# A four-layer graph network: the last chunk's width, one set of stores, and the query buffers of the attention

**Profile.** One profiled execution on the slowest core, in us unless ns is written; L12 is line 12 of the kernel. 1 busy time (PEld: TensorE's weight loads), 2 busy tenths in 40 slices (PEclk: granted clock), 3 DMA queues, 4 the chain that ended last, 5 costly groups with the idle time before them and its releaser, 6 DMA issues. The chain is left out here.

```text
span 2252.7 us, 40377 instructions
## 1 busy us (share of the span) xinstructions
PE 2001.0 (89%) x13171; PEld 980.8 (44%) x13172; DVE 1747.2 (78%) x2466; ACT 1487.4 (66%) x2155; POOL 473.2 (21%) x488
## 2 busy tenths in 40 slices
PE   4888888998599999999989798888888896999998
PEld 3555554666355555555532222222222221454545
DVE  7999994898477777777779999999999997542222
ACT  4998884665587788888878787878878785100000
POOL 3554452111011111111110202049202011310000
PEclk9999999999799999999989999999999999999999
DMA  0000002566600000000044444444444442100000
GB/s 23 0 0 0 0 0 81 174 233 227 176 8 12 8 12 8 12 9 11 8 109 117 113 120 113 121 113 117 113 117 113 117 113 68 28 1 1 1 10 20
DMA packets 278738, 147.76 MB, mean 66 GB/s; under 512 B 175251, under 2 KB 274345, under 8 KB 278594
## 3 DMA queue, kind: packets, MB, share of 16 engines
q1 hardware_dynamic: 276108, 144.60, 23.0%
q10 hardware_dynamic: 2486, 1.26, 0.2%
HBM read 103.40 MB, written 42.38 MB: 65 GB/s over the span
## 5 line engine op out<-in xcount | busy, mean ns | idle before, releaser
L1675 DVE SCALAR_TENSOR_TENSOR counts<-counts,att_a 128x1792 f32<-128x1792 f32 x263 | 530.6, 2063 | 24.6 <-ACT counts L1646 24.6
L1646 ACT ACTIVATE counts<-ps 128x896 f32<-128x896 f32 x526 | 453.8, 915 | 107.2 <-PE ps L1573 106.1
L1573 PE MATMUL ps<-att_q,att_k 99*128 99x448 bf16 x1400 | 337.2, 365 | 27.2 <-issue 24.6
L1582 PE MATMUL ps<-counts,att_v 128*32 128x448 f32 x2104 | 258.0, 563 | 40.9 <-DVE counts L1675 12.2
L499 ACT ACTIVATE counts<-ps 128x899 f32 x261 | 246.6, 945 | 42.3 <-PE ps L446 41.4
L1573 PEld LDWEIGHTS ps<-att_q,att_k 99*128 99x128 bf16 x1400 | 110.1, 99 | 355.9 <-issue 166.4
L1427 DVE CUSTOM_DVE_ANT_1 counts<-ps,counts 128x768 f32<-128x768 f32 (+1 forms) x200 | 194.9, 974 | 77.1 <-ACT counts L1393 71.7
L1427 DVE CUSTOM_DVE_ANT_0 max_rise<-ps,max_rise 128x768 f32<-128x768 f32 (+1 forms) x200 | 194.8, 974 | 75.0 <-ACT max_rise L1393 64.8
L619 PE MATMUL ps<-counts 128*128 128x512 bf16 (+1 forms) x1050 | 207.7, 359 | 18.4 <-DVE counts L687 18.4
L638 ACT ACTIVATE ch_aggt<-ps 128x512 f32<-128x512 f32 (+1 forms) x21 | 11.6, 552 | 300.1 <-PE ps L619 300.1
L442 PE MATMUL ps<-hot 128*128 128x192 bf16 (+1 forms) x523 | 159.0, 322 | 56.5 <-ACT hot L502 47.3
(11 more groups left out here) (235 smaller groups left out, 3227.8 us busy)
## 6 DMA issues: line engine op xcount, KB each, us to landing
att_k<-keys SPq DMA_DIRECT2D x175, 198.0 KB
att_v<-values SPq DMA_DIRECT2D x175, 128.0 KB
counts_turned<-counts SPq DMA_DIRECT2D x25, 784.0 KB, 4.9
att_a<-counts_turned SPq DMA_DIRECT2D x175, 112.0 KB
max_q<-queries SPq DMA_DIRECT2D x25, 192.0 KB, 3.0
att_q<-queries SPq DMA_DIRECT2D x24, 173.2 KB
queries<-fl_cuts SPq DMA_DIRECT2D x24, 128.0 KB
keys<-fl_cuts SPq DMA_DIRECT2D x24, 128.0 KB
```

Source lines behind the costliest of these rows:

```text
L1573: last = nc.tensor.matmul(m.bank[2 * (n % NS) + z][:, 0:CW], k[i][:, 2 * h + z, :], q[:, 2 * h + z, :], start=True, stop=True)
L1582: last = nc.tensor.matmul(m.bank[2 * NS + d % 2][VW * z:VW * (z + 1), 0:CW], vv[d // 2 % DG][:, head, :], quad[(2 * SB * c + d) % NQ][:, z ...
L1646: nc.scalar.activation(e[n % NE][:, :, :], m.ps[:, 2 * (n % NS):2 * (n % NS) + 2, 0:CW], ACT.Exp).then_inc(exped, 1)
L1675: v.scalar_tensor_tensor(w, w, FINITE, a[i % DG][:, :].unsqueeze(1).to_broadcast([P, 4, CW]), op0=ALU.min, op1=ALU.mult).then_inc(weighed, 1)
```

**Old kernel.**

| | before |
|---|---|
| median of 3 runs | 2254.03 us |
| the profiled execution's own time, and its span | 2254.46 us, 2252.7 us |
| TensorE matmul busy | 2001.0 us (89%) |
| VectorE busy | 1747.2 us (78%) |
| ScalarE busy | 1487.4 us (66%) |
| GpSimd busy | 473.2 us (21%) |
| VectorE, counts times exponentials (L1675), both forms | 530.6 and 182.0 us busy, 24.6 and 4.4 us idle before them for ScalarE |
| matmuls of the convolutions (L619), first form | 207.7 us busy, 359 ns each |

**Task.**

```python
# N = 3125 nodes, 100000 edges, D = 128; deg = clipped in-degrees; all float32
x = layernorm(x + relu(segment_sum((x[src] + rel[type]) @ Wn, dst) * deg**-0.5 + x @ Wl))
# attention over the edges and one loop per node, 8 heads of 16
Q, K, V = relu(x @ Wq + bq)[row], relu(x @ Wk + bk)[col], (x @ Wv)[col]
alpha = segment_softmax(sum(Q * K, head), row)
x = layernorm(x + segment_sum(V * alpha, row) + b)
x = layernorm(x + conv(x, w2))                       # one graph convolution, without loops
x = layernorm(x + conv(relu(conv(x, w3a) + b3a), w3b) + b3b)  # two, with loops
```

**Change tried.** In the first layer and the convolutions the last chunk is 320 columns wide, its used columns rounded up to 64, where it was 384. The last chunk's key gaps are stored from SyncE's queue, and no longer from ScalarE's behind its stores of the keys. In the attention a fifth query buffer lies in the 64 padding columns of the count matrix (14 blocks of 64 columns hold one pair of heads); the pairs of heads of all chunks go round the five buffers, and the first pair of a chunk is loaded in the middle of the chunk before. The padding is set to zero by GpSimd in the last chunk. The copy of a chunk's sums out of PSUM moves from VectorE to ScalarE, ahead of the seventh exponential of the next chunk.

```diff
+USED = tuple(min(k * P, -(-(N - at * P) // 64) * 64) for k, at in zip(CHUNKS, FIRST))
...
-                n = CHUNKS[c] * P
+                n = USED[c]
                 at = FIRST[c] * P
...
-                        n, at = CHUNKS[c] * P, FIRST[c] * P
+                        n, at = USED[c], FIRST[c] * P
...
-                if p + 1 < NCH:
-                    store_gaps(sp, p)
+                store_gaps(sp, p)
...
             store_cuts(act, NCH - 1, 1, ks, K_PIECES, k_cut, k_stored)
-            store_gaps(act, NCH - 1)
...
+        NQS = HEADS // 2 + 1
+        PADS = ND - NP
+        pads = m.at[0:KM, 0:2 * CW // PADS, NP:ND].rearrange("k (z r) n -> k z r n", z=2)
...
-                sp.dma_start(q[0:rows, heads, :], qs[0:rows, heads, ds(c * CW, CW)]).then_inc(q_loaded[h], 16)
+                t = c * HP + h
+                slot = t % NQS
+                if t >= NQS:
+                    hold(sp, scored, PB * ((t - NQS) // HP + 1) - (HP - 1) + (t - NQS) % HP, m.passed)
+                src = qs[0:rows, heads, ds(c * CW, CW)]
+                if slot < HP:
+                    sp.dma_start(q[0:rows, 2 * slot:2 * slot + 2, :], src).then_inc(q_loaded[slot], 16)
+                else:
+                    for z in range(2):
+                        sp.dma_start(pads[:, z], src[:, z].rearrange("k (r n) -> k r n", n=PADS)).then_inc(q_loaded[slot], 16)
...
                     load_rows(c)
+                if c + 1 < NC:
+                    load_queries(c + 1, 0)
                 with sp.Fori(2, NDG) as g:
...
-                for h in range(HP):
-                    hold(sp, scored, PB * (c + 1) - (HP - 1) + h, m.passed)
+                for h in range(1, HP):
                     load_queries(c + 1, h)
...
+                if c == NC - 1:
+                    pool.wait_ge(scored, NC * PB)
+                    pool.memset(m.at[:, :, NP:ND], 0.0)
...
+            def take_sums(c):
+                act.wait_ge(summed, PB // 2 * (c + 1) + S0)
+                act.wait_ge(out_free, c + 1)
+                nc.scalar.activation(acc[:, :, :], m.ps[:, 2 * NS:2 * NS + 2, 0:CW], ACT.Copy).then_inc(acc_ready, 1)
+
             for n in range(NC * PB):
+                if n % PB == SUMS_AT and n > PB:
+                    take_sums(n // PB - 1)
...
-            def take_sums(c):
-                v.wait_ge(summed, PB // 2 * (c + 1) + S0)
-                v.wait_ge(out_free, c + 1)
-                v.tensor_copy(acc[:, :, :], m.ps[:, 2 * NS:2 * NS + 2, 0:CW]).then_inc(acc_ready, 1)
```

More of the change, by code:

```diff
@@ L633, in _ @@
             for i in range(3 * NCH):
-                n = CHUNKS[i % NCH] * P
+                n = USED[i % NCH]
                 act.wait_ge(summed, i + 1)
@@ L1179, in _ @@
                             v.wait_ge(mixed, p)
-                        v.tensor_tensor(aggt[:, 0:n], aggr[:, 0:n], bank_agg[p % 2][:, 0:n], op=ALU.add)\
+                        v.tensor_tensor(aggt[:, 0:USED[p]], aggr[:, 0:USED[p]], bank_agg[p % 2][:, 0:USED[p]], op=ALU.add)\
                          .then_inc(agg_added, 1)
@@ L1473, in attend @@
         neg = more[:, :, :].rearrange("p z n -> p (z n)").bitcast(BF16)[0:3 * HEADS, 0:ND]
-        q_loaded = [ctx.enter_context(nc.semaphore(f"att_q{i}")) for i in range(HEADS // 2)]
+        q_loaded = [ctx.enter_context(nc.semaphore(f"att_q{i}")) for i in range(NQS)]
         slot_loaded = [ctx.enter_context(nc.semaphore(f"att_slot{i}")) for i in range(DG)]
@@ L1480, in attend @@
         S0 = DG * HP // 2
+        SUMS_AT = 6
         @block.sync
@@ L1567, in _, with scores @@
         def _(pe):
-            def scores(n, i, h):
+            def scores(n, i, h, slot):
                 if n >= NS:
@@ L1572, in scores @@
                 for z in range(2):
-                    last = nc.tensor.matmul(m.bank[2 * (n % NS) + z][:, 0:CW], k[i][:, 2 * h + z, :],
-                                            q[:, 2 * h + z, :], start=True, stop=True)
+                    to = m.bank[2 * (n % NS) + z][:, 0:CW]
+                    if slot < HP:
+                        last = nc.tensor.matmul(to, k[i][:, 2 * h + z, :], q[:, 2 * slot + z, :], start=True, stop=True)
+                    else:
+                        last = nc.tensor.matmul(to.rearrange("p (r n) -> p r n", n=PADS), k[i][:, 2 * h + z, :], pads[:, z],
+                                                start=True, stop=True)
                 last.then_inc(scored, 1)
@@ L1601, in chunk @@
                     for h in range(HP):
+                        t = c * HP + h
                         if i == 0:
-                            pe.wait_ge(q_loaded[h], 16 * (c + 1))
-                        scores((c * SB + i) * HP + h, i % DG, h)
+                            pe.wait_ge(q_loaded[t % NQS], (16 if t % NQS < HP else 32) * (t // NQS + 1))
+                        scores((c * SB + i) * HP + h, i % DG, h, t % NQS)
                         if h % 2 == 0:
@@ L1647, in _ @@
                                      ACT.Exp).then_inc(exped, 1)
+            take_sums(NC - 1)
         @block.vector
@@ L1720, in _ @@
                 weights(c + 1, 0)
-                take_sums(c)
                 weights(c + 1, 1, range(1))
@@ L1728, in _ @@
             rest(NC - 1)
-            take_sums(NC - 1)
             weigh_rows(NC - 1)
```

**Forecast.** The prediction took TensorE to bound the convolutions, VectorE the first layer's cuts and the attention, and key stores the first layer's end. Savings of 6 + 1 + 3 + 10 = 20 us gave 2234 us, range 2224 to 2243.

**Outcome.** Change in run time: -0.47%.

The changed kernel takes 2244.15 us (median of 5 runs, 2240.88 to 2245.76) against 2254.03 us (5 runs, 2251.81 to 2256.88): ratio 0.9953, 95% interval 0.9939 to 0.9968. That is 9.9 us less, where 20 us were forecast; 2244.15 lies just above the range's upper end of 2243.

What follows compares the result with a forecast made beforehand.

Steps and rivals of the forecast that it cites:

- 1 us for the first layer: First layer, narrower last chunk: 2.0 us at most, counted as 1 us because VectorE's cuts end later than TensorE.
- 3 us for the stores of the key gaps: End of first layer: issuing the last key gaps from SyncE beside the key stores saves 3 of ScalarE's 3.67 us.
- 10 us for the attention: Attention's six changes of chunk: earlier first query load and copy moved off VectorE save 10 us in all.
- The 6 us for the convolutions: Convolutions, bound by TensorE: three narrower chunks on the chain save 2.0 us each, about 6 us.
- the 24 us: Attention: most that VectorE's waits and sums copy could give, about 4 us at each of six changes of chunk.
- The strongest way to a slower kernel: Attention: strided query buffer and ScalarE's copy cost 3 us more per change, 18 us in all: 2262 us; slower 0.03.

**Why the prediction was wrong.**

The direction was right and the sum twice too large: 2234 us was forecast, 2244.15 us measured, against 2254.03 us before. Three terms of the sum failed: 1 us for the first layer and 3 us for the stores of the key gaps, of which nothing came, and 10 us for the attention, of which the trace of the whole change shows 6.2 us. The 6 us for the convolutions came.

**The main cause of the gain** is two places. The narrower chunk alone took the kernel to 2248.69 us from 2254.77 us (ratio 0.9975, 0.9965 to 0.9984), and the attention's edits alone to 2244.15 us from 2254.05 us (0.9957, 0.9943 to 0.9971). In the trace of the whole change the convolutions are 7.0 us shorter (340.6 to 333.6 us) and the attention 6.2 us (761.5 to 755.3 us). The exact split isn't settled, since the two alone add up to more than both together, and the attention of the same code differs by about 2 us from trace to trace.

**The convolutions: 6 us forecast, right.** TensorE is the chain there, and 75 matmuls of 64 fewer columns are 2.0 us, three times. In the traces with the narrow chunk this stage takes 333.2 to 334.5 us, with the wide one 340.5 to 340.6 us.

**The first layer: 1 us forecast, nothing measured.** From the first to the last product with the relations' weights it takes 155.6 us with either width. The prediction said itself that VectorE ends later than TensorE there, and counted 1 us all the same: the step that failed was to let a part of TensorE's earlier end come through. In the changed kernel VectorE sums two rows of blocks right ahead of its cuts (start, us, engine, line, what, in the timeline):

```profile
540.79 6.74 DVE L1214 TENSOR_REDUCE out_norm<-counts 128x1 f32<-128x3136 bf16 x2
547.44 0.55 DVE L1221 TENSOR_REDUCE counts<-fl_qk 128x1 f32<-128x384 f32 x1
```

VectorE is busy without a gap from there up to the sum that frees TensorE's next step, so TensorE's earlier end only makes its wait for that sum longer, first before, then after the change:

```profile
553.71 1.62 PE L974 MATMUL ps<-fl_w,fl_aggt 128*128 128x128 f32 x6 [2.43 <-DVE fl_aggt L1180]
```

```profile
554.94 1.62 PE L974 MATMUL ps<-fl_w,fl_aggt 128*128 128x128 f32 x6 [3.41 <-DVE fl_aggt L1179]
```

**The stores of the key gaps: 3 us forecast, nothing that can be told from zero.** From the first layer's last sum to the next stage's first load it is 30.3 to 32.0 us in the three traces with ScalarE's queue and 30.5 to 31.7 us in the five with SyncE's. The prediction named the reason, that two queues may slow each other, and sized it too small: the six issues, 3.67 us behind the keys, take 7.91 us beside them, and the stage starts 4.1 us after the last one where it was 2.0 us. The step that failed was to count an earlier issue as an earlier landing. Why the landing took longer stays open: the DMA engines are fully busy from 574 to 577 us (share 1.02 to 1.07), but hardly from 583 to 585 us, just before the stage starts (0.09 and 0.01). The Trainium skill's page "DMA: Bandwidth & Descriptors", section "Issuing engines are not separate DMA queues", states that DMAs from different engines run on the same 16 DMA engines, and that issuing from several saves only the sequencer's time. The trace agrees as far as it goes: counted from the first layer's last sum, the issues end 2.4 us earlier, and the next stage starts after 31.3 us where it was 31.5.

**The attention: 10 us forecast, 6 to 9 us measured in the traces** (755.3 us with the whole change, 752.9 us with the attention's edits alone, 761.5 us before). With these edits alone the kernel's time fell by 0.43%, 9.7 us, so that the 10 us can't be refuted for them alone; within the whole change they didn't come. The reason given for expecting less than half of the 24 us was right: the second pair of heads is loaded no earlier than before. In the changed kernel TensorE makes the first pair's scores at once, and then waits 3.54 us for the second pair's queries. The step that failed is what VectorE's waits were to give back. Its first wait at a change was to shorten by about a microsecond; on the mean of the six changes it fell from 2.13 to 1.47 us, and the waits ahead of the next three pieces of its main work grew from 1.50 to 2.78 us together. So VectorE's idle time ahead of its main work didn't fall at all, 30.6 us in the whole attention against 29.0. What went is seven copies of 1.08 us from VectorE and a part of the first wait; what came is the wait behind ScalarE's copy, the transposes and the next scores.

**Where the rest was** is shown outright by two runs. With the queries never loaded again for later chunks the kernel took 2223.14 us (ratio 0.987, 0.9854 to 0.9887). With all loads kept, and only the second and third pair issued ahead of the third slot of keys, counts and values on the same queue, it took 2223.23 us (0.9864, 0.9847 to 0.9882). That slot has a wait of its own, for the sums of an earlier block, and everything behind it on SyncE waits with it. So about 21 us more were to be had, and the fifth buffer alone couldn't give them: it freed the place for a load and left the load where it stood in the queue.

The prediction called 24 us the most that the changes of chunk could give. That was about right: the changed kernel's 9.9 us and these 21 us make 31 us, of which about 7 are the convolutions', and with the queries in front the attention takes 734.0 us in its trace, 27.5 less than before. What the prediction left out is that TensorE's clock falls too. These rows are of the changed kernel (stretch, us, busy time of TensorE, its weight loads, VectorE, ScalarE, GpSimd, then the granted clock, the DMA share and GB/s):

```profile
core 0: us, PE busy (x) PEld busy (x) DVE busy (x) ACT busy (x) POOL busy (x), PEclk, DMA share, GB/s
1247.00:1250.00 3.00, 0.60 (x6) 0.11 (x2) 3.00 (x3) 1.41 (x2) 0.00 (x0) 1.00 0.76 185
...
1252.00:1254.00 2.00, 2.00 (x10) 0.33 (x10) 0.81 (x1) 0.92 (x1) 0.00 (x0) 0.50 0.00 0
1254.00:1256.00 2.00, 2.00 (x8) 0.51 (x10) 1.21 (x1) 1.32 (x2) 0.00 (x0) 0.50 0.08 19
```

After the wait of 3.54 us the granted clock is 0.50, that is 1.2 GHz, and the sums with the values take 1.72 us there and 0.96 us at full clock. With the queries in front, the same change of chunk runs at 1.00 throughout:

```profile
1247.00:1250.00 3.00, 1.84 (x16) 0.39 (x12) 3.00 (x2) 2.00 (x4) 0.00 (x0) 1.00 0.46 129
1250.00:1253.00 3.00, 2.39 (x20) 0.47 (x12) 3.00 (x3) 2.54 (x4) 0.00 (x0) 1.00 0.50 133
```

The Trainium skill's "TensorE: Matmul & The Clock Gate", Part 1, gives 1.2 GHz for the idle state and 2.4 GHz for the busy one; the 0.50 and 1.00 here agree.

The kernel before has the low clock at its changes of chunk too. Worked out from the granted clock of every 4 us of the attention, TensorE ran at 0.50 around the six changes for about 44 us before, 31 us in the changed kernel and 7 us with the queries in front. What that is worth in time, apart from the waits themselves, no run shows.

**The strongest way to a slower kernel** that the prediction named was a strided query buffer that slows TensorE, and a copy that holds ScalarE up. The first didn't come: two score matmuls from the padding columns take 0.55 us, two from the ordinary buffer 0.54 or 0.55 us at full clock. The second came only in part: behind the copy and the transposes VectorE waits 1.05 us, where it waited 0.45.

**What to carry to other kernels.**

A further buffer lets a load go earlier only if the load is also issued earlier: look at what stands before it on its queue, and at the wait that this has. Moving a short copy off the busiest engine is worth its full time only if that engine wasn't about to wait at that place anyhow: by one trace, 7.6 us of copies went here and 5.4 us of waits came. And an earlier issue in front of a stage that waits for DMA to land is worth nothing until the landing itself is earlier.

**What the runs showed of the hardware that was not expected.**

A DMA's issue on a hardware queue isn't of fixed length: the same six stores of key gaps took 3.67 us on ScalarE's queue once the keys were out, and 7.91 us on SyncE's beside them. One such issue took 0.59 us on ScalarE's queue, with the DMA engines' share at 0.5 and less, and up to 2.17 us on SyncE's while the share was above 1.0. A wait of TensorE of 3.54 us was followed by half its clock for several microseconds (0.50 from 1252 to 1256 us), which fell on the sums that the next step needed.
